# Two edits at the seam of a graph stage and an expert stage: where raw matrices are waited for, and which engine zeroes a table

### What does this kernel compute?

```python
u = mish(concat([x, agg]) @ W3 + b3)          # node stage
y = x + u @ W4 + b4
x = x_in + layernorm(y) * gamma + beta
xl = layernorm(x)                              # tokens of the experts
gate_logits = xl @ gate_weight.T               # routing head
top_vals, top_idx = top_k(gate_logits, 2)
routing_w = softmax(top_vals)
h = silu(einsum('td,efd->tef', xl, w1))        # masked mean per expert
h_mean = h_sum / max(counts, 1)
y_mean = einsum('ef,edf->ed', h_mean, w2)
out = x + einsum('tk,tkd->td', routing_w, y_mean[top_idx])
```

### What was edited?

The node stage no longer waits at its end for the raw matrices in the slots. Their semaphores are allocated around both stages, and TensorE waits for each matrix in the routing head before it transposes it. The two halves of the gate table are zeroed by ScalarE at the start of its program, no longer by GpSimd.

```diff
         w_raw = sb("w_raw", [P, 2 * KC, HID], F32)
+        w1_raw_in = [top.enter_context(nc.semaphore(f"w1_raw_in{k}")) for k in range(RAW)]
...
-        w1_in = [sem(f"w1_in{k}") for k in range(RAW)]
+        w1_in = T["w1_raw_in"]
...
                 sp.dma_start(w1_raw[:, e % RAW], w1_rows[e]).then_inc(w1_in[e % RAW], 16)
-            for k in range(RAW):
-                sp.wait_ge(w1_in[k], ((EARLY + RAW - 1 - k) // RAW + 1) * 16)
             for k in range(2):
                 sp.wait_ge(xl_stored[k], 32 * (BLOCKS // 2))
...
+        w1_raw_in = T["w1_raw_in"]
...
-            for part in (gw3a, gw3b):
-                nc.gpsimd.tensor_scalar(part[:], ones[0:ROWS, 0:1].to_broadcast(list(part.shape)), 0.0, None, ALU.mult).then_inc(S["gw_zeroed"], 1)
-
             pool.wait_ge(S["tiles_ready"], 1)
...
+            for part in (gw3a, gw3b):
+                nc.scalar.activation(part[:], ones[0:ROWS, 0:1].to_broadcast(list(part.shape)), ACT.Copy, scale=0.0).then_inc(S["gw_zeroed"], 1)
             hi_w1(FIRST_HALF, FIRST_LO)
...
                     if e >= EARLY + WS:
                         pe.wait_ge(w1_in[e - EARLY - WS], 16)
+                    else:
+                        pe.wait_ge(w1_raw_in[e % WS], (e // WS + 1) * 16)
```

### What does the profiler show before the change?

The page is one execution under the profiler, slowest core; times in us unless marked ns, Lnnn a source line. Parts: engine busy times, 40 slices in busy tenths (PEclk is TensorE's granted clock), DMA queues, the critical chain, the costliest instruction groups (busy, mean ns, idle before and its releaser), DMA issues. The chain is left out here.

```text
span 1152.2 us, 18654 instructions
## 1 busy us (share of the span) xinstructions
PE 1046.1 (91%) x5522; PEld 866.0 (75%) x5522; DVE 975.9 (85%) x1633; ACT 828.7 (72%) x997; POOL 669.7 (58%) x522
## 2 busy tenths in 40 slices
PE   2993899999999999999999999999949999568984
PEld 2772788888888888888888888888737777568972
DVE  6750599999999999999999999999974888785677
ACT  3211799999999999999999999999833545344530
POOL 3245777878778777778777777776141220035420
PEclk9996899999999999999999999999979999868996
DMA  6735766666666676666666666666020121444493
GB/s 182 261 114 137 161 127 133 134 132 134 131 131 135 131 134 134 129 134 134 129 130 133 130 137 131 129 135 134 34 73 2 56 98 43 129 144 118 131 311 130
DMA packets 129065, 148.73 MB, mean 129 GB/s; under 512 B 72573, under 2 KB 81158, under 8 KB 128893
## 3 DMA queue, kind: packets, MB, share of 16 engines
q0 software_dynamic: 38576, 97.54, 39.3%
q1 hardware_dynamic: 89611, 48.75, 16.0%
q10 hardware_dynamic: 786, 1.30, 0.3%
HBM read 137.00 MB, written 15.66 MB: 132 GB/s over the span
## 5 line engine op out<-in xcount | busy, mean ns | idle before, releaser
L1003 PE MATMUL ps<-W2h,w1l_w3l 128*128 128x512 f32 x1264 | 426.3, 398 | 0.0
L798 POOL DMA_INDIRECT gath<-dst_table,idx_sl x158 | 263.9, 1670 | 54.3 <-issue 47.4
L1003 PEld LDWEIGHTS ps<-W2h,w1l_w3l 128*128 128x128 f32 x1264 | 227.3, 189 | 38.5
L1003 PE MATMUL ps<-W2l,w1l_w3l 128*128 128x512 f32 x632 | 248.1, 393 | 0.0
L811 POOL DMA_INDIRECT gath<-src_table,idx_sl x156 | 187.3, 1201 | 101.3 <-PE ps L998 58.6
L1003 PEld LDWEIGHTS ps<-W2l,w1l_w3l 128*128 128x128 f32 x632 | 118.9, 188 | 27.0
L820 POOL TENSOR_TENSOR msg_lo<-act,msg_hi 128x512 fp32r<-128x512 f32 x77 | 122.9, 1596 | 24.9 <-DVE msg_hi L939 24.9
L889 DVE TENSOR_TENSOR agg<-agg,ps 125x512 f32 x166 | 114.1, 687 | 14.6 <-PE ps L1049 7.6
L845 ACT ACTIVATE act<-ps 128x1024 f32<-128x1024 f32 x79 | 81.1, 1027 | 37.1 <-issue 21.6
L901 DVE SCALAR_TENSOR_TENSOR act<-act,ps 128x1024 f32<-128x1024 f32 x79 | 95.9, 1214 | 2.1 <-ACT act L866 2.1
L930 DVE TENSOR_TENSOR w1l_w3l<-act,w1l_w3l 128x1024 fp32r<-128x1024 f32 x79 | 96.2, 1218 | 0.0
(11 more groups left out here) (358 smaller groups left out, 2325.9 us busy)
## 6 DMA issues: line engine op xcount, KB each, us to landing
ea_sl<-ea_scr SPq DMA_DIRECT2D x158, 64.0 KB
w_all<-in_L_ffn_w_dram SPq DMA_DIRECT2D x16, 512.0 KB, 9.0
ea_scr<-in_edge_attr_dram POOLq DMA_DIRECT2D x1, 5000.0 KB
w_raw<-in_L_ffn_w_dram SPq DMA_DIRECT2D x9, 512.0 KB, 7.6
w_late<-in_L_ffn_w_dram SPq DMA_DIRECT2D x7, 512.0 KB, 6.2
w_raw<-in_L_gnn_W_dram SPq DMA_DIRECT2D x3, 1024.0 KB, 11.0
gath<-src_table,idx_sl POOLq DMA_INDIRECT x158
gath<-dst_table,idx_sl POOLq DMA_INDIRECT x158
```

The costliest lines, as they stand in the source:

```text
L798: pool.indirect_dma_start(out=gath[:, k, j, :], out_offset=None, in_=dst_table[:, :], in_offset=bass.IndirectOffsetOnAxis(ap=idx_sl[:, p % ...
L1003: return nc.tensor.matmul(ps_2[:, p % 2, j, :], part[:, p % 2, d, j * P:(j + 1) * P], weights[:, d, :], start=False, stop=last)
```

### How fast was the old version?

| what | value |
|---|---|
| device time, three executions | 1154.44, 1151.12, 1151.12 us; median 1151.12 us |
| profiled execution, its own time | 1153.83 us |
| profiled execution, span | 1152.2 us |
| mean granted TensorE clock | 0.955 of full speed |
| busy share of the span | TensorE 91%, VectorE 85%, ScalarE 72%, GpSimd 58% |
| granted clock 1010 to 1014, 1014 to 1018, 1026 to 1030 us | 0.50, 0.93, 0.50 |
| VectorE busy from 1014 to 1030 us, four stretches of 4 us | 3.56, 3.52, 3.90, 3.86 us |

### What happened to the run time?

About level: a run takes 0.41% less time than it did.

The changed kernel took 1147.23 us (median of 7, 1145.16 to 1150.0) against 1151.12 us (median of 7, 1150.59 to 1154.44) for the kernel before: ratio 0.9959, 95% interval [0.9945, 0.9974], so 3.9 us less, with 3.0 to 6.3 us inside the interval. The profiled execution of after was its fastest, 1145.16 us with a span of 1143.5 us; that of before, 1153.83 us, lies near the top of its range. Their spans differ by 8.7 us, more than twice the difference of the medians, so the pair shows where time can go but overstates how much.

A forecast was written before the change was run, and what follows sets the result against it. The prediction took SyncE's wait for the last raw matrix to bound the seam and VectorE's routing chain to set the pace behind it. Sum: 3.4 + 0.8 = 4.2 us less, likeliest 1146.9 us, range 1144.5 to 1150.8.

The forecast's parts named there:

- The seam: Between node stage and expert stage: without SyncE's wait VectorE arrives last, and the seam shortens by 1008.4 - 1005.04 = 3.4 us.
- the work behind moved with it: Behind the seam VectorE's routing chain sets the pace, so the head and all behind it moves earlier by its gain.
- the sum: At the seam: last matrix issued at 1003.83 us plus 4.6 us wait gives 1008.4, against VectorE out of work at 1005.04.
- a barrier that stays: At the seam: the barrier and the clearing of semaphores behind the removed wait were expected to stay.
- No new wait behind the seam: Routing head: TensorE's first new wait is for expert 5, issued early; expert 8 is transposed some 7 us in; none expected.
- The first routing operation: VectorE's first in the expert stage: 1.16 us beside GpSimd's zeroing, 0.33 for an equal shape; possibly another 0.8 us gained.
- The cause that was doubted: GpSimd's zeroing slows VectorE's first routing operation; doubted because later operations also ran beside the zeroing.
- ScalarE off the path: ScalarE's zeroing takes about 1.5 us, 1.1 of them in its own wait for the first transposes; no cost expected.
- the 1.80 that the prediction left: ScalarE's slack ahead of the exponential, 1.80 us, taken as left after its zeroing.
- The clock as the way to slower: Expert loop: TensorE's 0.50 clock returns later, ten more microseconds cost 5 us, about 1152 us; chance of slower 0.06.
- The range: Whole kernel: forecast time between 1144.5 and 1150.8 us, likeliest 1146.9 us.

### Why was the prediction right?

The prediction gave 1146.9 us, 4.2 us less than before; measured were 1147.23 us and, in a second series, 4.3 us less than before. The main cause of the gain is the wait that SyncE no longer makes at the end of the node stage. In four profiles of kernels with that wait, VectorE's idle time between the stages was 5.64, 3.72, 2.57 and 4.30 us, mean 4.06; in three without it, 0.89 each time. That is 3.2 us of the 3.9 to 4.3 measured. With the wait moved alone, and GpSimd still zeroing, the kernel took 2.9 us less than before. In all four profiles with the wait the expert stage began 0.42 us after the raw matrix issued last had landed; in the three without it the stage began 1.3, 3.8 and 4.5 us before that landing.

**The seam, forecast at 3.4 us.** The mechanism was right: the stage left when the last raw matrix had landed, and VectorE had had nothing to do since its last copy. Right also that the work behind moved with it: the row table and the gathers still wait for VectorE, and expert_i came 5.6 us earlier in the profiled pair. The size was near for the mean (3.2) but off for the profile that it was read from (4.75). There the sum took the landing at 1008.4 us, from the one wait of 4.6 us. But that wait ended when the last matrix but one had landed (the semaphores of that trace have it complete at 1008.38 us). SyncE's waits of the kernel before hold a second one, booked to the line of the stage's exit, and that one is for the matrix issued last:

```profile
SPq L1092 <- DMA w_raw<-in_L_ffn_w_dram: 1.1, 1, 1.1
```

That matrix landed at 1009.68 us by its semaphore (both waits together, 5.7 us, put it at 1009.5), which leaves 0.4 us for the exit, not the 1.7 us that the sum left to a barrier that stays. Every profile with the full wait has that second part (1.1 to 1.4 us), and with it the idle time equals the wait less 0.1 to 0.2 us. That the two errors met in the mean is luck: one profile showed a long landing, and the sum counted only part of it.

**No new wait behind the seam.** The prediction argued from the first and the last of the four matrices, experts 5 and 8, that TensorE would not wait for them. This step failed as stated. With both edits TensorE did wait, for those in between: 0.85 us for the matrix of expert 6 in one profile, and in the other 0.31 us (the weight loads) for expert 6 and 0.24 us for expert 7; with the wait moved alone it did not wait. It cost nothing, since these transposes are done before the counts that TensorE waits for next: in the same profile it then idled 1.33 us for VectorE's mask:

```profile
1010.78 0.61 PE L1891 MATMUL f_ps_m<-msum,ones 125*128 125x16 f32 x2 [1.33 <-DVE msum L1763]
```

**The first routing operation, forecast at 0.8 us with doubt.** The cause that was doubted is shown: this operation took 1.15 or 1.16 us in all three profiles with GpSimd's zeroing beside it and 0.33 us in all five with ScalarE's. From it to VectorE's last table of the head (expert_i) it took 18.3 to 18.7 us with GpSimd's zeroing and 17.4 to 17.8 with ScalarE's. In the profiled pair only 0.5 us of the 0.8 arrived: in the changed kernel the matmuls of the counts ran at a granted clock of 0.50 and took 0.61 and 0.58 us, where in the kernel before they had 1.00 and took 0.40 and 0.37, and VectorE waited 0.51 us for them. Profiles alike in that wait differ by 0.9 us: 18.3 and 17.4 without it, 18.7 and 17.8 with it.

**ScalarE off the path.** Right: 1.43 us of zeroing, forecast at 1.5, and ScalarE still waits for VectorE ahead of the exponential. But the slack there is 0.85 us and not the 1.80 that the prediction left. Nearly all of the difference is VectorE's: from the stage's start to its input of the exponential it took 5.77 us with GpSimd's zeroing (only the wait moved) and 4.88 us with ScalarE's.

**The clock as the way to slower.** The prediction feared about 1152 us if TensorE's low clock came back later. In the first expert tiles it did differ: a mean of 0.56 of full speed, mostly the 1.2 GHz level, or 1.00, the 2.4 GHz level. One tile step cost 1.2 us more at the low one, and the stretch from the first gather to it 2.0 us more. But both stand between two profiles of the kernel before, which were alike in TensorE's work ahead of it (2.9 and 3.0 busy us of the last 5), so one profile with the low clock is no sign of the edits. Over whole executions the clock went the other way than feared: the median of the mean granted clock was 0.953 in two series of the kernel before and 0.957 and 0.958 with both edits. The range, 6.3 us wide, is narrower than the spread of single executions of the kernel before, 1147.8 to 1156.6 us.

**What stays open.** The zeroing moved alone gave 3.0 us in one series and 1.5 in another, where the trace shows 0.8. The 0.8 lies inside both intervals (0.3 to 3.9 and 0.5 to 3.1 us). Part of the surplus may be the clock: with only the zeroing moved the mean granted clock over whole executions was 0.0029 above that of the kernel before (95% interval 0.0016 to 0.0041), which by an estimate from the executions on record goes with 0.8 us. With only the wait moved it was 0.953, as before. So a zeroing on ScalarE goes with a somewhat higher clock; by what path, no row shows. The parts alone, 2.9 and 1.5 to 3.0, add up to 4.4 to 5.9 us against 3.9 and 4.3 for both; the intervals are too wide to say whether that is more than spread. Waits for gathered rows were shorter in the profiles with ScalarE's zeroing, but a link to an operation some 90 us earlier was not shown.

### What carries over to other kernels?

A wait at the end of a stage for data that only the next stage uses is paid by every engine; the same wait at the first use may cost nothing. Here it was 0 to 0.9 us on an engine with slack, and the engine that sets the pace idled 0.89 us in place of 2.6 to 5.6. Before the gain is summed, look which transfer each wait ended with, and for all waits on that transfer, those booked to the stage's exit too: the longest wait listed here was not the one for the matrix issued last. And where a term is the landing time of a transfer, one profile gives one draw of it: two profiles of the kernel before differed here by 1.9 us, half of the whole gain.

### What did the runs show of the hardware?

The cost of leaving one stage and entering the next is small. When the transfers were what was awaited, the new stage began 0.42 us after the last had landed, in four profiles of four. With the transfers out of the way it was 0.3 us from VectorE's last operation to the first work of the new stage, and 0.89 us to VectorE's own, which waits for four iotas of GpSimd.

GpSimd's zeroing of 80x1001 elements began 0.05 us ahead of VectorE's first routing operation, and that one took 1.15 us instead of 0.33. But the next operations, among them two that read two tensors from SBUF, ran in 0.32 to 0.33 us each while the zeroing, 2.75 us long by the profile, was still going on. The Trainium skill, on the page "SBUF — State Buffer", section "SBUF: two separate sides", says that VectorE operations with two SBUF inputs and GpSimd operations that read SBUF contend for an exclusive pair of ports, and that whichever starts first keeps it for the whole instruction while the other fully blocks. The delayed first operation fits that such operations hinder each other; the length doesn't, as the block lasted 0.8 us of 2.75 and the later ones met none. By this case's rows the price is one short delay at the start, unless the profile's span of the GpSimd operation, which is rough, is longer than the time in which it really reads.

The last of five loads of 512 KB, issued over some 6 to 7 us, kept SyncE waiting 2.8, 3.8, 4.4 and 5.7 us in four executions whose program up to there was the same. A few late parts make much of the difference. Of the sixteen parts of that load, all landed between 1006.06 and 1006.13 us in the execution with the shortest wait; in the one with the longest fourteen had landed by 1007.82 us, and the last two came at 1008.48 and 1009.68.
